# Wider bias, gelu, centring and square instructions, with gelu and y in fixed buffers

**Profiler page.** The page is one execution under the profiler, slowest core; times in us unless marked ns, Lnnn a source line. Parts: engine busy times, 40 slices in busy tenths (PEclk is TensorE's granted clock), DMA queues, the critical chain, the costliest instruction groups (busy, mean ns, idle before and its releaser), DMA issues.

```text
span 731.4 us, 13290 instructions
## 1 busy us (share of the span) xinstructions
PE 590.5 (81%) x4776; PEld 446.9 (61%) x4798; DVE 611.2 (84%) x1056; ACT 406.2 (56%) x703; POOL 345.3 (47%) x302
## 2 busy tenths in 40 slices
PE   0307468879999999899899899999999999999453
PEld 0205356648578587587587586687587577668221
DVE  6997498478898899899999998888898889888842
ACT  1608326153575665755755755755765666575442
POOL 3574792575695686776776865420121111111100
PEclk9999688889999999999999999999999999999876
DMA  6941011400101111111101101101001001100000
GB/s 224 410 199 30 1 43 37 167 15 16 40 20 30 30 30 29 29 29 29 29 20 38 21 22 45 20 26 44 15 16 30 19 12 29 29 10 6 15 15 12
DMA packets 29541, 34.31 MB, mean 47 GB/s; under 512 B 18004, under 2 KB 19412, under 8 KB 28604
## 3 DMA queue, kind: packets, MB, share of 16 engines
q1 hardware_dynamic: 29068, 30.63, 13.9%
q10 hardware_dynamic: 432, 3.15, 1.2%
HBM read 24.07 MB, written 10.96 MB: 48 GB/s over the span
## 4 chain that ended last, share of the span: by engine, by line
PE 49%; DVE 25%; issue 10%; ACT 2%; POOL 1%; DVEq 0%; POOLq 0%; ACTq 0%
PE bank L1066 18%; PE bank L1139 10%; PE bank L1080 8%; PE bank L1094 7%; DVE arena L878 3%; DVE small L883 3%; PE bank L1117 3%; DVE attn_work L798 2%; DVE arena L900 2%; DVE arena L812 2%; PE bank L973 2%; PE bank L1041 2%; DVE arena L868 1%; ACT arena L524 1%; PE bank L1006 1%
## 5 line engine op out<-in xcount | busy, mean ns | idle before, releaser
L1066 PEld LDWEIGHTS bank<-xT,wqkv_sb 128*128 128x128 f32 x2016 | 230.2, 193 | 9.7 <-issue 9.6
L1066 PE MATMUL bank<-xT,wqkv_sb 128*128 128x128 f32 x2016 | 230.7, 276 | 0.0
L399 POOL TENSOR_TENSOR small<-small 128x1 f32<-128x1 f32 x63 | 36.0, 571 | 245.9 <-DVE small L872 140.5
L1139 PE MATMUL bank<-wout_sb,arena 128*128 128x512 f32 x168 | 82.2, 634 | 19.5 <-DVE arena L812 19.5
L1080 PE MATMUL bank<-w2T,arena 128*128 128x512 bf16 x315 | 77.9, 390 | 7.4 <-ACT arena L524 6.3
L538 ACT ACTIVATE arena<-arena,small 128x1024 f32<-128x1024 f32 x42 | 49.9, 1234 | 58.9 <-DVE small L893 58.9
L854 DVE SCALAR_TENSOR_TENSOR arena<-bank,small,arena 128x512 f32<-128x512 f32 x84 | 61.9, 747 | 24.0 <-PE bank L1094 22.0
L1094 PE MATMUL bank<-w1T,arena 128*128 128x512 bf16 x335 | 79.8, 381 | 1.2 <-ACT arena L531 1.0
L551 ACT ACTIVATE arena<-arena,small 128x512 bf16<-128x512 f32 x84 | 59.6, 710 | 26.8 <-DVE small L861 26.8
L559 ACT ACTIVATE arena<-arena 128x512 f32<-128x512 f32 x84 | 52.7, 627 | 32.2 <-DVE arena L854 28.9
L792 DVE TENSOR_TENSOR_SCAN attn_work<-decay_pattern,attn_work 128x544 f32<-128x544 f32 x42 | 69.4, 1692 | 0.0
(11 more groups left out here) (148 smaller groups left out, 1039.5 us busy)
## 6 DMA issues: line engine op xcount, KB each, us to landing
arena<-in_L_ffn_w_dram SPq DMA_DIRECT2D x2, 4096.0 KB, 22.1
h_sb<-token_rows SPq DMA_DIRECT2D x21, 256.0 KB
out_dram<-arena SPq DMA_DIRECT2D x20, 256.0 KB
token_rows<-kst SPq DMA_DIRECT2D x16, 256.0 KB, 2.6
wqkv_sb<-in_L_attn_w_qkv_dram SPq DMA_DIRECT2D x1, 3072.0 KB, 25.0
token_rows<-in_txt_dram SPq DMA_DIRECT2D x1, 1232.0 KB
w1T<-in_x_dram SPq DMA_DIRECT2D x1, 1024.0 KB, 5.6
wout_sb<-in_L_attn_w_out_dram SPq DMA_DIRECT2D x1, 1024.0 KB, 19.1
```

Source lines behind the costliest of these rows:

```text
L1066: ins = nc.tensor.matmul(bank[:, f * P:(f + 1) * P], wqkv_sb[:, k, w0 + f * P:w0 + (f + 1) * P], xT[:, k, :], start=(k == 0), stop=(k == D ...
L1139: ins = nc.tensor.matmul(ps_o[:, :], outT[:, k * P:(k + 1) * P], wout_sb[:, k, :], start=(k == 0), stop=(k == DC - 1))
```

**Timings so far.**

| | us |
|---|---|
| median of 3 runs | 730.8 (730.63 to 731.64) |
| profiled execution, its own time | 733.14 |
| profiled execution, span of its trace | 731.4 |
| PE (TensorE matmul) busy | 590.5 (81%) |
| PEld (TensorE weight load) busy | 446.9 (61%) |
| DVE (VectorE) busy | 611.2 (84%) |
| ACT (ScalarE) busy | 406.2 (56%) |
| POOL (GpSimd) busy | 345.3 (47%) |
| chain that ended last: PE, DVE, issue | 49%, 25%, 10% of the span |

**Task.**

```python
def activation_quant(x):
    scale = 127.0 / jnp.clip(jnp.max(jnp.abs(x), axis=-1, keepdims=True), EPS, None)
    return jnp.clip(jnp.round(x * scale), -128.0, 127.0) / scale
def bitlinear(x, w, b):
    xq = activation_quant(x)
    wq = weight_quant(w)                       # ternary weights
    return jnp.einsum('bsd,fd->bsf', xq, wq) + b
...
h = bitlinear(x, w1, b1)                       # 512 -> 2048
h = jax.nn.gelu(h, approximate=False)
h = layernorm(h, gamma, beta)                  # over the 2048
return bitlinear(h, w2, b2)                    # 2048 -> 512
```

**Modification.** The gelu result and the normalized y each get a buffer of their own, the same in every step. The two banks of the first product become one tensor of 1024 columns; `bias1` and `gelu` work on 1024 columns instead of 512, `square3_of` and the centring of `norm3` on 2048. The centring no longer waits for the squares. In each engine's step the order changes: the last group of the first product moves behind the transposes of the denominators, the second product's second half moves ahead of the third group, and on VectorE and ScalarE the second half of bias and gelu moves behind the residual, the division and `xT_out`.

```diff
--- before.py
+++ after.py
@@ -99,8 +99,9 @@
         w1_raw = arena[:, 0, :]
         w2_raw = arena[:, 1, :]
-        ff = [arena[:, 0, 0:FF], arena[:, 0, FF:2 * FF]]
-        z3_half = [low_half(ff[0]), low_half(ff[1])]
+        g_ff = arena[:, 0, 0:FF]
+        y_ff = arena[:, 0, FF:2 * FF]
+        z3_half = low_half(y_ff)
         yqT = arena[:, 0, 2 * FF:2 * FF + FF // 2].bitcast(bf16).rearrange("p (f n) -> p f n", f=FC)
         FREE = 2 * FF + FF // 2
         b2_bc = arena[:, 0, FREE:FREE + D]
@@ -152,14 +153,17 @@
         dec_e = col(44, DC)
         stats1 = col(48, 6)
         stats2 = col(54, 6)
-        sums3, squares3 = col(60, 4), col(64, 4)
+        sums3 = col(60, 2)
         square3 = col(68)
         den_inv = col(96, HEADS)
-        banks = [ctx.enter_context(nc.psum_tensor(f"bank{i}", [P, 512], f32)) for i in range(8)]
-        ps_t, ps_q, ps_k, ps_v, ps_f0, ps_f1, ps_o, ps_s = banks
+        banks = [ctx.enter_context(nc.psum_tensor(f"bank{i}", [P, 512], f32)) for i in range(4)]
+        pair = ctx.enter_context(nc.psum_tensor("bank_pair", [P, 2 * 512], f32))
+        banks += [ctx.enter_context(nc.psum_tensor(f"bank{i}", [P, 512], f32)) for i in (6, 7)]
+        ps_t, ps_q, ps_k, ps_v, ps_o, ps_s = banks
+        ps_f0, ps_f1 = pair[:, 0:512], pair[:, 512:1024]
         ps_f = [ps_f0, ps_f1]
         ps_t_half = ps_t[:, 0:D // 2].bitcast(f16)
         ps_f_half = [ps_f0[:, :].bitcast(f16), ps_f1[:, :].bitcast(f16)]
...
@@ -531,10 +535,10 @@
                 nc.scalar.activation(xqT, ps_t_half.rearrange("p (a n) -> p a n", a=DC),
                                      ACT.Identity, bias=half_down).then_inc(xqT_ready, 1)
-            def z3_in(t, half):
+            def z3_in(t):
                 act.wait_ge(sc3_ready, t + 1)
                 for g in range(2):
-                    part = ff[half][:, 1024 * g:1024 * g + 1024]
+                    part = y_ff[:, 1024 * g:1024 * g + 1024]
                     nc.scalar.activation(part, part, ACT.Identity, bias=half_up, scale=sc3
                                          ).then_inc(z3_ready, 1)
@@ -545,18 +549,15 @@
                                      den_inv.unsqueeze(2).to_broadcast([P, HEADS, D // HEADS]), ACT.Copy
                                      ).then_inc(den_all_ready, 1)
-            def square3_of(t, half):
+            def square3_of(t):
                 act.wait_ge(mean3_ready, t + 1)
-                for j in range(FG):
-                    nc.scalar.activation(square_out[:, 512 * j:512 * j + 512],
-                                         ff[half][:, 512 * j:512 * j + 512], ACT.Square, bias=neg_mean3,
-                                         accum_out=squares3[:, j:j + 1]).then_inc(squared3, 1)
-
-            def gelu(t, half, groups):
-                for j in groups:
-                    act.wait_ge(gpre_ready, 4 * t + j + 1)
-                    part = ff[half][:, 512 * j:512 * j + 512]
-                    nc.scalar.activation(part, part, ACT.Gelu, accum_out=sums3[:, j:j + 1]).then_inc(gelu_ready, 1)
+                nc.scalar.activation(square_out, g_ff, ACT.Square, bias=neg_mean3, accum_out=square3
+                                     ).then_inc(squared3, 1)
+
+            def gelu(t, g):
+                act.wait_ge(gpre_ready, 2 * t + g + 1)
+                part = g_ff[:, 1024 * g:1024 * g + 1024]
+                nc.scalar.activation(part, part, ACT.Gelu, accum_out=sums3[:, g:g + 1]).then_inc(gelu_ready, 1)
             def step(s, half, rows):
@@ -569,21 +570,20 @@
                 if rows:
                     rows_out(s + K_LEAD)
                 if has(s, 0):
-                    gelu(s, half, (0,))
+                    gelu(s, 0)
                 if has(s, 1) and has(s, 2):
                     carry(s + 1)
-                if has(s, 0):
-                    gelu(s, half, (1,))
                 if has(s, 1):
                     den_out(s + 1)
-                if has(s, 0):
-                    gelu(s, half, (2, 3))
-                    square3_of(s, half)
                 if has(s, 2):
                     xT_out(s + 2)
+                if has(s, 0):
+                    gelu(s, 1)
+                    square3_of(s)
+                if has(s, 2):
                     exps(s + 2, (0,))
                 if has(s, 0):
-                    z3_in(s, half)
+                    z3_in(s)
                 if has(s, 2):
                     exps(s + 2, (1,))
@@ -844,43 +844,35 @@
                 V.tensor_scalar(xc, xc, sc2, ROUND_HALF, MULT, ADD).then_inc(z1_ready, 1)
-            def bias1(t, half, groups):
+            def bias1(t, g):
                 if is_static(t) and t == 0:
                     dve.wait_ge(bc_in, 48)
                 dve.wait_ge(r1_ready, t + 1)
-                wait_reuse(dve, z3_T, 2 * (t - 1))
-                for j in groups:
-                    dve.wait_ge(ff1_done, 4 * t + j + 1)
-                    V.scalar_tensor_tensor(ff[half][:, 512 * j:512 * j + 512], ps_f[j % 2][:, :], r1,
-                                           b1_bc[:, 512 * j:512 * j + 512], MULT, ADD).then_inc(gpre_ready, 1)
+                dve.wait_ge(ff1_done, 4 * t + 2 * g + 2)
+                part = slice(1024 * g, 1024 * g + 1024)
+                V.scalar_tensor_tensor(g_ff[:, part], pair[:, :], r1, b1_bc[:, part], MULT, ADD
+                                       ).then_inc(gpre_ready, 1)
             def mean3(t):
-                dve.wait_ge(gelu_ready, 4 * t + 4)
-                V.tensor_reduce(sum3, sums3, AX.X, ADD).then_inc(sum3_ready, 1)
-                dve.wait_ge(sum3_ready, t + 1)
-                V.tensor_scalar(neg_mean3, sum3, -1.0 / FF, None, MULT).then_inc(mean3_ready, 1)
-
-            def norm3(t, half):
+                dve.wait_ge(gelu_ready, 2 * t + 2)
+                V.tensor_scalar(neg_mean3, sums3[:, 0:1], sums3[:, 1:2], -1.0 / FF, ADD, MULT
+                                ).then_inc(mean3_ready, 1)
+
+            def norm3(t):
                 dve.wait_ge(mean3_ready, t + 1)
-                for j in range(FG):
-                    part = ff[half][:, 512 * j:512 * j + 512]
-                    dve.wait_ge(squared3, 4 * t + j + 1)
-                    V.scalar_tensor_tensor(part, part, neg_mean3, gamma_bc[:, 512 * j:512 * j + 512], ADD, MULT
-                                           ).then_inc(yg_ready, 1)
-                V.tensor_reduce(square3, squares3, AX.X, ADD).then_inc(square3_ready, 1)
-                dve.wait_ge(square3_ready, t + 1)
+                wait_reuse(dve, z3_T, 2 * t)
+                V.scalar_tensor_tensor(y_ff, g_ff, neg_mean3, gamma_bc, ADD, MULT).then_inc(yg_ready, 1)
+                dve.wait_ge(squared3, t + 1)
                 V.tensor_scalar(ve3, square3, 1.0 / FF, LN_EPS, MULT, ADD).then_inc(ve3_ready, 1)
-            def affine3(t, half):
-                y = ff[half]
+            def affine3(t):
                 dve.wait_ge(rstd3_ready, t + 1)
-                dve.wait_ge(yg_ready, 4 * t + 4)
-                V.scalar_tensor_tensor(y, y, rstd3, beta_bc, MULT, ADD).then_inc(y_ready, 1)
-
-            def largest3(t, half):
-                y = ff[half]
+                dve.wait_ge(yg_ready, t + 1)
+                V.scalar_tensor_tensor(y_ff, y_ff, rstd3, beta_bc, MULT, ADD).then_inc(y_ready, 1)
+
+            def largest3(t):
                 dve.wait_ge(y_ready, t + 1)
-                V.tensor_reduce(amx3, y, AX.X, MAX, apply_absolute_value=True).then_inc(amx3_ready, 1)
+                V.tensor_reduce(amx3, y_ff, AX.X, MAX, apply_absolute_value=True).then_inc(amx3_ready, 1)
             def scale3(t):
                 dve.wait_ge(amx3_ready, t + 1)
@@ -912,29 +904,27 @@
                     running_sum(s + 1, 0)
                     query_sum(s + 1)
                 if has(s, 0):
-                    bias1(s, half, (0, 1))
+                    bias1(s, 0)
                 if has(s, 1):
                     invert(s + 1)
-                if has(s, 0):
-                    bias1(s, half, (2, 3))
                 if has(s, 2):
                     norm1_apply(s + 2, half)
                 if has(s, -1):
                     residual2(s - 1, 1 - half)
-                if has(s, 0):
+                if has(s, 1):
+                    divide(s + 1)
+                if has(s, 0):
+                    bias1(s, 1)
                     mean3(s)
-                if has(s, 1):
-                    divide(s + 1)
-                if has(s, 0):
-                    norm3(s, half)
+                    norm3(s)
                 if has(s, 1):
                     residual1(s + 1, 1 - half)
                 if has(s, 0):
-                    affine3(s, half)
+                    affine3(s)
                 if has(s, 1):
                     norm2(s + 1, 1 - half)
                 if has(s, 0):
-                    largest3(s, half)
+                    largest3(s)
                 if has(s, 1):
                     norm2_apply(s + 1, 1 - half)
                 if has(s, 0):
```

(34 more changed lines are left out.)

**Outcome.** New time over old: 1.0265, so slower.

| | before | after |
|---|---|---|
| median, us | 731.15 (4 runs) | 751.08 (4 runs) |
| ratio of the two | | 1.0265, 95% interval 1.0247 to 1.0283 |
| span of the profiled execution, us | 731.4 | 749.1 |
| mean granted TensorE clock | 0.953 | 0.938 |

A forecast was written before the change was run, and what follows sets the result against it. VectorE was taken to set the pace of a step, TensorE and VectorE waiting on each other in later steps. Added: 1.4 us on 13 steps and 0.6 us on 8, 18 + 5 = 23 us, giving 753 us, 737 to 766.

The forecast's parts named there:

- 5.0 us of TensorE work: TensorE ahead of the second bias: second product's half 1.89, first product's two quarters about 0.95 each, two transposes 0.60 each.
- the affine at 453.0 us: VectorE in a step with rows: affine instruction starts at about 453.0, where it started at 451.07 before.
- 1.4 us a step: Net cost put on each of 13 steps with rows, part of 2 us being given back; 18 us together.
- 0.6 us more a step: Net cost put on each of 8 later steps; 5 us together.
- opposite case: Output projection starts about 0.5 us earlier; if TensorE's cycle is the limit, 21 steps give 720 us; chance of faster 0.16.
- 18 us of waiting in the steps with rows: Forecast loss over 13 steps with rows, at 1.4 us each.
- 5 us in the later ones: Forecast loss over 8 later steps, at 0.6 us each.
- saved fixed costs: VectorE: one centring of 2.35 us for four (2.8), cheaper bias pairs, two small reductions gone; about 1.2 us a step.

**Why the prediction was right on the time and half right on the cause.**

The forecast was 753 us (737 to 766), slower; the change measured 751.08 against 731.15 us, a ratio of 1.0265 (1.0247 to 1.0283).

**The main cause of the measured slowdown is TensorE's clock.** In the steps that make rows, TensorE stands idle for 1.8 to 2.55 us ahead of the matmuls of the attention's denominators, until VectorE has the query sum that they read (before: at most 1.1 us in these steps). In eight of ten such steps the granted clock then falls from 1.00 to 0.50 (1.2 GHz). The work behind it, the second product's second half and the third group of the first product, is what the new order put ahead of VectorE's second bias, so its slowness goes straight onto VectorE's path: the half took up to 3.57 us instead of 1.89, and the second bias began 7.1 to 8.8 us after the start of the denominator matmuls, against 6.3 us in the two steps in which the clock stayed up. With eight throwaway matmuls in that gap, and nothing else altered, the changed kernel took 734.44 us, 1.0038 (1.0022 to 1.0053) times the time before. So 16.6 of 19.9 us were the clock. The changed kernel bears it out without them: its two steps at the full clock took 28.97 and 28.98 us, as with the throwaway matmuls, the other eight 29.9 to 32.2. The forecast did not have this term at all; it worked with durations at the full clock.

The Trainium skill, in "TensorE: Matmul & The Clock Gate", "Part 1: The HAM clock gate", says that the throttled state is the default and that activity lifts it, and gives 426.7 ns from one 512-column matmul to the next at 1.2 GHz and 215.7 ns at 2.4 GHz. By that an estimate for eight is 3.41 and 1.73 us. The trace agrees: eight took 3.57 us in a slow step and 1.89 us in a fast one, the end of the last one included, and the next group started 3.37 us after the start of the slow eight and 1.73 us after that of the fast ones.

**Right: VectorE's path gets longer by serial waits.** The forecast let the second bias wait for 5.0 us of TensorE work, then bias, gelu, mean and centring follow one another. The trace shows the waits in every step: 25.6 us in total of the mean for the gelu, 25.6 us of the division for the transposes (before: none and 3.6 us). Against them stand 15.2 us less busy time and about 20 us of other waits saved, of which 7.7 us were lost again in waits that grew.

**Mis-sized: what that costs a step.** From the first bias to the affine instruction VectorE took 10.74 us in a step before. The forecast put the affine at 453.0 us in the trace, where the first bias of that step starts at 440.3, which makes this 12.7 us; the same step took 11.67 us with the clock held up, and 13.36 us in the changed kernel. Of that excess of 1.0 us, about 0.55 lies ahead of the second bias, which in that step began 4.44 us after the denominator matmuls ended and not 5.0: the forecast added whole durations of pipelined matmuls, but a group of eight, 1.89 us long, lets the next one start 1.73 us after its own start, and the transposes follow each other by 0.44, not 0.60 us. The rest lies behind it: from there to the affine 6.0 us, where the forecast had 6.5. The forecast's 1.4 us a step was thus too much for the waits (0.8 us: 28.9 against 28.1 us with the clock held up) and too little for waits and clock together (2.4 us: 305.2 - 281.2 us over ten steps).

**Wrong: the late steps.** Where no rows are made, 0.6 us more a step was forecast. A step there takes 25.7 instead of 25.9 us. The waits that the forecast added were no extra there, for VectorE already had others in the kernel before: from the first bias to the affine it took 10.9 us, before 11.3. The forecast's opposite case, that hiding the wait for the division brings the output projection forward, was at work too, yet gave little: from the denominator matmuls to the output projection TensorE took 5.22 us (before 6.25), but of that 1.03 us, 0.92 us are given back before the next denominator matmuls (20.53 against 19.61 us). TensorE there waits for ScalarE's copy of the transposed z3, the quantized row, which is ready 22.5 us after the denominators (before 22.6):

```profile
594.88 1.67 PE L1080 MATMUL bank<-w2T,arena 128*128 128x512 bf16 x7 [0.84 <-ACT arena L524]
...
562.96 1.67 PE L1071 MATMUL bank<-w2T,arena 128*128 128x512 bf16 x7 [1.45 <-ACT arena L528]
```

The first line is from the kernel before. The last ten steps are about 3.3 us faster together. In the steps with rows the gap ahead of the denominators grew mainly because VectorE came later: after a step at the full clock the next denominator matmuls started 29.6 us after the last ones (before 28.5), while TensorE was ready for them after 27.25 us (before 27.5).

So 753 us was met by luck, by terms that offset each other. The forecast had 18 us of waiting in the steps with rows and 5 us in the later ones. The profiled executions show 8 us of waiting in ten steps with rows (289.2 - 281.2 us, the clock held up), 16 us of clock loss that the forecast had not counted (305.2 - 289.2 us), and 6 us gained everywhere else.

**Neither half of the change explains it alone.** The new widths with the old order took 750.2 us at an undiminished clock (0.952): there the wide bias has to wait for both groups (58.7 us in all, before 22.0), the output projection starts later (about 7.0 us after the denominator matmuls in steps with rows, before 6.3), and the first residual waits for it (36.4 us, before 16.0). The new order with the old widths took 778.6 us, its clock loss included. The gap goes with the order: ahead of the denominator matmuls TensorE stood idle 1.8 to 2.6 us in the ten steps with rows with the new order alone, at most 0.9 us with the new widths alone. The new order fills the wide bias's wait, for with the clock held up the two together took 734.4 us, against 750.2 with the widths alone; but it leaves the gap. What is left with the clock held up, 0.8 us in a step with rows and 2.9 us in all (734.4 against 731.5), goes with the mean's wait for the gelu (1.2 us a step) and the division's for the transposes (0.9); no run took these away alone, and `norm1_apply`, longer by 6.2 us in all, is a rival, so this is read from the trace and not shown.

On the saved fixed costs: four centring instructions of 512 columns took 2.80 us together, one of 2048 columns takes 2.35, so about 0.15 us for each of three starts. The Trainium skill, in "VectorE: DVE Perf Modes", section "The TRN2 errata", says that operations with an SBUF source pay a fixed cost for each instruction and not a factor; the two rows agree with that.

**What to carry to other kernels.**

Before wider instructions are credited with their saved starts, see what they no longer overlap: a wide consumer of two banks waits for both, and its own consumer for all of it. When an order change lengthens TensorE's wait at one place, look at the granted clock right behind that wait, and at whether the work there lies on the path; a clock loss shows as the same TensorE instructions with longer durations and not as idle time of TensorE. A few throwaway matmuls in the gap are a cheap way to tell a clock loss from a waiting loss.

**What was not expected of the hardware.**

In the changed kernel every gap of 2.36 to 2.55 us in TensorE's work, once a step of about 30 us, was followed by a granted clock of 0.50; after gaps of 1.1 us and less at the same place in the ten steps with rows, in the kernel before, it stayed at 1.00. The length of the gap alone does not decide it. After gaps of 1.77 to 1.78 us in the changed kernel the clock fell in one step and stayed in two; with the new order alone it fell after all three gaps of that length, and stayed at 1.00 after one of 2.45 us. Ahead of the ten steps, both before and after the change, it fell behind a gap of 1.47 us. In a slow step the four matmuls of the third group took up to 1.91 us instead of 1.03, by the half clock.
